# Forming the low halves of the middle layers' weights on VectorE alone, with their loads issued earlier

## What was changed

GpSimd's `split_layer2` is gone; VectorE forms all six low halves in its own, waiting for each high half by itself instead of for all six at once. SyncE issues the loads for layers 2 and 3 in step 2 directly behind batch 2's x and rows, ahead of batch 0's edge rows.

```diff
--- before.py
+++ after.py
@@ -188,7 +188,6 @@
             w2_raw.append((buf, n, size))
             n += size
         assert n == L2_BLOCKS
-        W2_BY_POOL = 3
 
 
         h_ps = ps("h_ps", [P, 4, S])
@@ -337,6 +336,8 @@
                                  ).then_inc(wo_loaded[at.buf], 16)
                     if not is_step(j, odd, 0):
                         load_x(at)
+                if is_step(j, odd, 2):
+                    layer23_loads()
                 at = At(j, odd, 6)
                 if at.on:
                     if is_last(at):
@@ -372,8 +373,6 @@
                     passed()
                     sp.dma_start(p_minus[P - 1:P, 0, :], edges[0:1, 0, :]).then_inc(edges_swapped, 16)
                     sp.dma_start(p_plus[0:1, 1, :], edges[P - 1:P, 1, :]).then_inc(edges_swapped, 16)
-                if is_step(j, odd, 2):
-                    layer23_loads()
 
             pipeline(sp, step, 6, 3)
             sp.wait_ge(y_stored[0], 16 * (B // 2 + 1))
@@ -437,14 +436,6 @@
                 nc.gpsimd.dma_start(target[:], row.partition_broadcast(P).unsqueeze(1).to_broadcast([P, ST, H]),
                                     accum_op=ALU.add).then_inc(signal, 16)
 
-            def split_layer2():
-
-                for n, (buf, block, size) in enumerate(w2_raw[:W2_BY_POOL]):
-                    pool.wait_ge(w2_split_act, n + 1)
-                    nc.gpsimd.tensor_tensor(w2_lo[:, block:block + size, :], buf[:],
-                                            w2_hi[:, block:block + size, :].bitcast(F32), ALU.subtract
-                                            ).then_inc(w2_split_step, 1)
-
             def add_layer0_bias(at):
                 if not at.on:
                     return
@@ -488,8 +479,6 @@
                     add_layer3_beta(ln3)
                     return
                 add_layer0_bias(l0)
-                if is_step(j, odd, 3):
-                    split_layer2()
                 if not is_last(l3):
                     inverse_deviation(2, l3)
                 mean3(ln3)
@@ -836,8 +825,8 @@
 
             def split_layer2():
 
-                dve.wait_ge(w2_split_act, len(w2_raw))
-                for buf, block, size in w2_raw[W2_BY_POOL:]:
+                for n, (buf, block, size) in enumerate(w2_raw):
+                    dve.wait_ge(w2_split_act, n + 1)
                     nc.vector.tensor_tensor(w2_lo[:, block:block + size, :], buf[:],
                                             w2_hi[:, block:block + size, :].bitcast(F32), ALU.subtract
                                             ).then_inc(w2_split_step, 1)
```

## The program it belongs to

```python
x = _L0_cond_ref(x, expert, Wi, bi, Wo, bo, gamma, beta)  # gelu(x @ Wi[e] + bi) @ Wo[e] + bo, residual, layernorm
x = _L1_cond_ref(x, A_grid, B_grid, dt)                   # finite differences along both axes, Euler step, relu
x = _L2_cond_ref(x, condition, w1_nr, w2_nr, ...)         # one of three small MLPs, residual, layernorm
x = _L3_cond_ref(x, domain_id, down_W, up_W, expert_W, ...)  # adapter with a 64-wide expert, residual, layernorm
```

## The kernel as it stood

| what | before |
|---|---|
| time, median of 3 runs | 421.04 us (420.98 to 421.62) |
| the profiled execution, its time and its span | 421.63 us, 419.7 us |
| TensorE matmul, VectorE, ScalarE, GpSimd busy | 91%, 78%, 61%, 44% |
| mean granted TensorE clock | 0.974 |
| VectorE, batch 1's six products from 53.26 us on (q, uv, uv, w, p_plus, p_minus) | 0.69, 0.69, 0.69, 2.87, 1.76, 1.75 us |
| TensorE idle before layer 2's first product, waited for `x2T_lo` (L851) | 4.8 us |
| granted clock, 60 to 64 us; 68 to 71; 71 to 74; 74 to 76 | 1.00; 0.50; 0.52; 1.00 |
| batch 2's x and rows issued by SyncE; edge rows of batch 0; first and last load of layers 2 and 3 | 36.64 and 37.24; 43.64 and 44.35; 44.95 and 50.13 us |
| batch 3's xT, wi, wo issued; batch 1's edge rows issued | 51.37, 51.98, 52.57; 64.67 and 65.28 us |
| DMA engines busy and rate, 36 to 46 us; 50 to 56 us | 0.44, 81 GB/s; 1.02, 353 GB/s |

### Its profile

One profiled execution on the slowest core, in us unless ns is written; L12 is line 12 of the kernel. 1 busy time (PEld: TensorE's weight loads), 2 busy tenths in 40 slices (PEclk: granted clock), 3 DMA queues, 4 the chain that ended last, 5 costly groups with the idle time before them and its releaser, 6 DMA issues.

```text
span 419.7 us, 8875 instructions
## 1 busy us (share of the span) xinstructions
PE 382.3 (91%) x2278; PEld 343.3 (82%) x2279; DVE 325.6 (78%) x720; ACT 257.1 (61%) x617; POOL 184.7 (44%) x285
## 2 busy tenths in 40 slices
PE   7797795999999899999999999999999999969891
PEld 5786684989988898989898989898998989857660
DVE  0268898898759898979894898989894948794443
ACT  1532564566848595958685595959583855744651
POOL 0103270516346473737370646465643707553442
PEclk9898996999999999999999999999999999998997
DMA  6997594739168675868685659594955713332524
GB/s 209 327 352 198 195 352 90 252 59 284 30 237 138 232 151 207 178 235 140 216 167 169 112 123 267 119 272 101 277 104 226 141 15 44 66 51 34 83 27 100
DMA packets 43726, 69.01 MB, mean 164 GB/s; under 512 B 9266, under 2 KB 35890, under 8 KB 39602
## 3 DMA queue, kind: packets, MB, share of 16 engines
q1 hardware_dynamic: 30194, 55.46, 37.1%
q0 software_dynamic: 12784, 12.32, 25.0%
q10 hardware_dynamic: 720, 0.87, 0.6%
HBM read 64.41 MB, written 4.19 MB: 163 GB/s over the span
## 4 chain that ended last, share of the span: by engine, by line
PE 47%; DVE 17%; ACT 9%; issue 9%; DMA 8%; POOL 7%; SPq 2%; ACTq 1%; POOLq 0%; DVEq 0%
PE o_ps L1030 13%; PE h_ps L1002 10%; PE l2o_ps L1002 4%; DMA x_sb<-in_rows 3%; PE l2h_ps L1002 3%; PE l2h_ps L1080 3%; POOL rstd L407 3%; DMA p_plus<-edges 3%; DVE stats L775 2%; ACT r L543 2%; PE l_ps L1137 2%; PE l_ps L1116 2%; PE l_ps L1138 2%; DVE r L769 2%; PE l_ps L1129 2%
## 5 line engine op out<-in xcount | busy, mean ns | idle before, releaser
L1030 PE MATMUL o_ps<-wo_sb,hT 128*128 128x256 f32 x512 | 117.3, 384 | 2.3 <-DVE f L798 2.3
L1030 PEld LDWEIGHTS o_ps<-wo_sb,hT 128*128 128x128 f32 x512 | 96.2, 192 | 15.0 <-issue 2.5
L543 ACT ACTIVATE r<-r,norm_shift,rstd 128x256 f32<-128x256 f32 x96 | 52.5, 594 | 82.9 <-POOL norm_shift L409 80.7
L404 POOL TENSOR_TENSOR veps<-mv,eps_sb 128x2 f32<-128x2 f32 x34 | 16.0, 471 | 179.1 <-DVE mv L782 178.0
L1002 PE MATMUL h_ps<-xT_hi,wi_lo 128*128 128x256 f32 x256 | 74.2, 290 | 7.6 <-DVE wi_lo L834 3.8
L1002 PE MATMUL h_ps<-xT_lo,wi_hi 128*128 128x256 f32 x256 | 73.0, 285 | 0.0
L1002 PE MATMUL h_ps<-xT_hi,wi_hi 128*128 128x256 f32 x256 | 72.9, 285 | 0.0
L574 ACT ACTIVATE hT<-h_ps,wo_sb 128x256 f32<-128x256 f32 x128 | 53.0, 468 | 19.1 <-PE h_ps L1002 12.8
L1002 PEld LDWEIGHTS h_ps<-xT_hi,wi_lo 128*128 128x128 f32 x256 | 49.6, 194 | 9.3 <-issue 7.1
L1002 PEld LDWEIGHTS h_ps<-xT_lo,wi_hi 128*128 128x128 f32 x256 | 49.7, 194 | 0.1
L1002 PEld LDWEIGHTS h_ps<-xT_hi,wi_hi 128*128 128x128 f32 x256 | 49.7, 194 | 0.0
(11 more groups left out here) (131 smaller groups left out, 920.2 us busy)
## 6 DMA issues: line engine op xcount, KB each, us to landing
wo_sb<-in_wo SPq DMA_DIRECT2D x15, 1028.0 KB, 7.3
wi_sb<-in_wi SPq DMA_DIRECT2D x15, 1024.0 KB, 5.1
xT_sb<-in_xT SPq DMA_DIRECT2D x16, 256.0 KB, 2.8
x_sb<-in_x SPq DMA_DIRECT2D x16, 256.0 KB, 6.0
rows_sb<-in_rows SPq DMA_DIRECT2D x16, 256.0 KB, 6.8
x_sb<-in_rows POOLq DMA_DIRECT2D x16, 256.0 KB, 7.8
x<-in_rows POOLq DMA_DIRECT2D x16, 256.0 KB, 6.2
y<-in_rows POOLq DMA_DIRECT2D x15, 256.0 KB, 6.4
```

What stands on the lines that cost most here:

```text
L404: nc.gpsimd.tensor_tensor(veps[k][:], mv[k][:, :, 1], eps_sb[k][:], ALU.add).then_inc(done, 1)
L543: nc.scalar.activation(r[k][:, s], r[k][:, s], ACT.Identity, bias=shift[k][:, s:s + 1], scale=rstd[k][:, s:s + 1]).then_inc(norm_act[k], 1)
L1030: mm = nc.tensor.matmul(o_ps[:, s, :], hT[at.buf][:, it, s * P:(s + 1) * P], wo_sb[at.buf][:, it * H:(it + 1) * H], start=(it == 0), stop= ...
```

## A guess before measuring

The prediction took TensorE, idle until VectorE's x2T_lo and then at half clock, as the bound. It expected the next hidden layer 2 to 3.5 us earlier, mostly lasting: 421.0 - 2.4 = 418.6 us, range 416.6 to 421.2 us.

## Measured

Run time stayed within half a per cent, up by 0.4%.

The changed kernel took 422.31 us (median of 18 runs, 421.21 to 423.78), the kernel before 421.0 us in the same comparison (18 runs). The ratio is 1.004, with a 95% interval of 1.0026 to 1.0053: slower by 0.4%, 1.3 us by the medians and 1.7 us by the ratio. The profiled executions have spans of 421.5 us after and 419.7 us before.

A forecast was written before the change was run, and what follows sets the result against it.

The forecast's parts named there:

- That GpSimd's subtractions stretch three of VectorE's products, and that VectorE forms the low halves 2 us sooner alone: Batch 1 on VectorE: w, p_plus, p_minus lose about 4.35 us, added subtractions cost some 2.4 us; x2T_lo about 2 us earlier.
- That the edge rows come 2 to 3 us later: Batch 0's edge rows: some 2.6 MB of moved loads, seven us of transfers, go ahead and delay them 2 to 3 us.
- That the delay fills TensorE's idle time before layer 2, so that layer 2 starts near 66.5 us: TensorE before layer 2: delayed batch 2 hidden layer fills most idle time; layer 2 starts about 66.5 us, not 67.75 us.
- That TensorE comes to layer 2 from work, at full clock: Layer 2 on TensorE: half clock may go; layer 2's start to next hidden layer takes 5.6 to 6.5 us, not 7.7.
- That TensorE carries a shift from there to the end: From the next hidden layer on: it starts 2 to 3.5 us earlier, and most of that should last to the end.
- The way to a slower kernel that the prediction named: Edge rows over 3 us late, half clock over batch 2's hidden layer, layer 2 near 70 us: 422.5 us; slower 0.14.

## Review

### Why the prediction was wrong

**The main cause.** The loads for layers 2 and 3, moved ahead of the two edge rows that TensorE's stencil of batch 0 waits for, delay this stencil by 5.19 us. With VectorE's splits kept and the loads put back, the kernel took 419.01 us, 0.9941 of the kernel before; the whole change gives 1.004. With the early loads alone it took 426.18 us, 1.0134. So the early loads cost 1.0% beside the splits and 1.3% without them, and turn a gain of 0.6% (2.5 us) into a loss of 0.4%.

**That GpSimd's subtractions stretch three of VectorE's products, and that VectorE forms the low halves 2 us sooner alone: right.** `w`, `p_plus` and `p_minus` fell from 2.87, 1.76 and 1.75 us to 0.69 us, and from batch 1's `f` to `x2T_lo` VectorE needs 13.68 us instead of 15.69 us. The run with the splits alone shows the same 13.68 us while the DMA engines carried 378 GB/s, so the transfers weren't what slowed it. The Trainium skill, SBUF — State Buffer, section "SBUF: two separate sides", says that a VectorE instruction with two inputs in SBUF and a GpSimd instruction that reads SBUF lock each other out for a whole instruction. The trace agrees: with GpSimd's splits in place and the loads early, VectorE's two-column `q_end` took 1.22 us instead of 0.15 us.

**That the edge rows come 2 to 3 us later: 5.19 us, and this is the step that failed.** Two delays add up. SyncE itself came late to them: the eleven loads took it from 37.66 to 44.71 us, 7.1 us where they took 5.7 us before (44.95 to 50.64 us), and the second row was issued 2.35 us later. Then 4.67 us passed from its issue to the stencil's start instead of 1.83 us, 2.84 us more. I had counted the transfers' time and not SyncE's.

**That the delay fills TensorE's idle time before layer 2, so that layer 2 starts near 66.5 us: wrong, it started at 70.47 us.** I followed the late stencil along TensorE alone. On that way it comes to layer 2 at 68.01 us; it then stood idle for 2.46 us until VectorE's `x2T_lo` was done. VectorE works in order, `f_new` waits for the stencil, and all of batch 1's stencil work, the splits and `x2T_lo` stand behind `f_new`. In the kernel before, this way had some 2.1 us of room: `f` waited for ScalarE until 51.81 us, `f_new` has to start 1.5 us ahead of it, and the stencil 2.0 us ahead of that, at 48.3 us instead of 46.18 us. A delay of 2 to 3 us would have cost at most 0.9 us of VectorE's gain, and layer 2 would have started at 65.7 to 66.6 us at full clock, as predicted; this is an estimate from these traces. The delay of 5.19 us overran the room by 3.07 us. The stencil at half clock, to which the forecast gave nothing, added 1.66 us (3.66 us to `f_new`; 2.00 us in a run where TensorE multiplied a tile of zeros up to the stencil, which then ran at full clock). Less VectorE's 2.01 us, this makes 2.72 us, and layer 2 started 2.72 us later than before.

**That TensorE comes to layer 2 from work, at full clock: wrong, the half clock was met twice.** The wait for the edge rows grew to 8.34 us, and the stencil behind it ran at half clock (0.62 granted from 50 to 56 us). Before layer 2 there were still 2.46 us of idle time and then half clock (0.61 from 71 to 74 us), though for less long: from layer 2's start to the next hidden layer 6.49 us instead of 7.72 us. To the `x2` transposes in step 4 it took 12.30 us instead of 13.31 us, so 1.0 us came back of the 1.3 us that full clock gives there (12.01 us with the splits alone). With a granted clock of 1.00 from 46 us on, in the run with the splits alone, the stretch from batch 0's `f` to these transposes is 3.3 us shorter than before, and 5.0 us shorter than in the changed kernel.

**That TensorE carries a shift from there to the end: right for this kernel.** Layer 2's 2.7 us less the 1.0 us are the stretch's 1.68 us, and the span grew by 1.8 us. It isn't so for every shift: with the splits alone the stretch was 3.3 us shorter, and from batch 0's `f` to the end 2.3 us were left.

**The way to a slower kernel that the prediction named is nearly what happened.** It had the edge rows over 3 us late, half clock behind the wait, layer 2 near 70 us and 422.5 us. They were 5.2 us late, layer 2 started at 70.47 us, and the time was 422.31 us. Only, the half clock lay over the stencil products (about 1.7 us of cost, where 3 us over batch 2's hidden layer were forecast) and was over before that layer was well begun, so that the two times lie 0.2 us apart is in part luck.

What stays open: how much of the 4.54 us from issue to landing is the order within SyncE's queue and how much the load on the DMA engines. Sent by GpSimd's queue at 44.40 us, the row also took 5.2 us, and the kernel took 421.26 us, level with the kernel before. The 1.7 us of half clock are read from traces; no run took the half clock away and left the rest as it was.

### What to carry to other kernels

Before a bulk load is moved forward, look for small transfers that it will stand in front of, and for who waits for them: here two rows of 1 KB, 1.83 us from issue to use before, held up TensorE by 5.2 us and then VectorE by 4.7 us. Then ask how much of the delay the engines behind it can absorb: here, by the estimate above, 2.1 us would have cost nothing as long as the clock stayed full. Follow a new delay along every engine that works in order behind it, not only along the one that first waits; the operation that gates the next stage may sit in another engine's order. And when a change has two parts, cost and try them apart: here one gained 0.6% and the other lost 1.0%.

### What the runs showed that I had not expected

- The time that SyncE needs to issue a load isn't fixed: two loads of 256 KB took 1.90 us in the changed kernel (at 38.12 us, right behind batch 2's rows), 0.91 us before (at 45.58 us). The DMA engines weren't full at that time (0.70 busy, 55 GB/s from 38 to 40 us), and why it took longer stays open.
- The length of TensorE's idle time alone didn't tell whether half clock followed. Behind 2.75 us of idle time it ran on at full clock in the run with the splits alone; behind 2.46 us in the changed kernel the clock fell after 1.2 us of work, and behind 2.00 us, with TensorE multiplying a tile of zeros for 7.5 us ahead of them, after 0.5 us.
- A VectorE operation of two columns took 1.22 us beside GpSimd's subtraction, eight times its 0.15 us: what it loses there goes by the other engine's operation, not by its own size.
